# A decoder kernel on one core: rope angles moved, the shared expert without a zero partner, a fourth first-half job, output stores over two queues

**Profile.** The page is one execution under the profiler, slowest core; times in us unless marked ns, Lnnn a source line. Parts: engine busy times, 40 slices in busy tenths (PEclk is TensorE's granted clock), DMA queues, the critical chain, the costliest instruction groups (busy, mean ns, idle before and its releaser), DMA issues.

```text
span 913.7 us, 16503 instructions
## 1 busy us (share of the span) xinstructions
PE 808.3 (88%) x5619; PEld 538.5 (59%) x5626; DVE 657.3 (72%) x1388; ACT 552.0 (60%) x1735; POOL 302.4 (33%) x266
## 2 busy tenths in 40 slices
PE   5998886659999288868999999999799999999997
PEld 4777675428877276625677777677444444444443
DVE  5774677858986499449999999796566665665554
ACT  3777764247776176736877878777444444445552
POOL 2111345730000776137545555451212222222210
PEclk9999987578999699979999999999999999999999
DMA  8970001245996221010000000002144444444421
GB/s 303 405 312 2 2 25 36 76 138 205 333 318 217 87 70 42 1 55 1 1 1 1 1 2 1 1 1 77 54 131 122 121 121 121 120 119 113 116 77 46
DMA packets 36176, 90.82 MB, mean 99 GB/s; under 512 B 6534, under 2 KB 9353, under 8 KB 35722
## 3 DMA queue, kind: packets, MB, share of 16 engines
q1 hardware_dynamic: 32314, 81.43, 27.4%
q0 software_dynamic: 3072, 8.30, 2.9%
q10 hardware_dynamic: 720, 0.20, 0.1%
HBM read 67.71 MB, written 22.29 MB: 99 GB/s over the span
## 4 chain that ended last, share of the span: by engine, by line
PE 46%; DVE 5%; ACT 2%; issue 1%; POOL 1%; DMA 1%; DVEq 0%; SPq 0%; ACTq 0%
PE xpr L1643 9%; PE xps L1643 9%; PE xpr L1541 7%; PE xpt L1658 5%; PE xpo L1658 4%; PE xpo L1588 4%; PE xpo L1578 3%; PE xps L1556 2%; PE xpt L1598 1%; PE xpt L1564 1%; DVE xqr L1848 1%; POOL xsr L1220 1%; DVE xt L1834 1%; DVE xqr L1831 1%; DVE xmx L1853 0%
## 5 line engine op out<-in xcount | busy, mean ns | idle before, releaser
L1235 POOL TENSOR_TENSOR m1ws<-rows,m1ws 128x768 f16<-128x768 f32 x32 | 52.5, 1642 | 185.0 <-ACT rows L1497 168.6
L1375 ACT ACTIVATE xsq<-xt 128x512 f16<-128x512 f32 x66 | 41.5, 629 | 111.2 <-DVE xt L1934 108.4
L1643 PE MATMUL xps<-red,m1ws 128*128 128x512 f16 x384 | 89.5, 383 | 2.6 <-DVE xt L1934 2.6
L1643 PE MATMUL xpr<-red,m1ws 128*128 128x512 f16 x384 | 88.1, 379 | 1.4 <-DVE xt L1934 1.4
L1215 POOL TENSOR_TENSOR xqr<-xqr,xt 128x512 f32<-128x512 f32 x48 | 66.1, 1379 | 53.4 <-DVE xt L1834 53.0
L1938 DVE TENSOR_TENSOR xsq<-xt,xsq 128x512 f16<-128x512 f32 x66 | 46.7, 707 | 45.6 <-ACT xsq L1375 45.5
L2073 POOL DMA_INDIRECT rows<-slots_out,slot x32 | 33.2, 1037 | 113.7 <-DMA slots_out<-rows 105.5
L1643 PEld LDWEIGHTS xps<-red,m1ws 128*128 128x128 f16 x384 | 37.8, 99 | 49.0 <-issue 5.0
L1643 PEld LDWEIGHTS xpr<-red,m1ws 128*128 128x128 f16 x384 | 37.5, 98 | 46.2 <-issue 1.6
L1312 ACT ACTIVATE xsq<-xpr 128x128 f32<-128x128 f32 x192 | 50.5, 283 | 16.0 <-PE xpr L1541 15.8
L1541 PE MATMUL xpr<-xparts,xhs 128*128 128x512 f16 x192 | 50.1, 401 | 5.6 <-DVE xt L1834 3.9
(11 more groups left out here) (317 smaller groups left out, 2079.0 us busy)
## 6 DMA issues: line engine op xcount, KB each, us to landing
rows<-in_m_w SPq DMA_DIRECT2D x33, 384.0 KB, 4.3
slots_in<-m0h SPq DMA_DIRECT2D x1, 8192.0 KB, 26.7
m0rg<-in_m_wgu SPq DMA_DIRECT2D x16, 512.0 KB, 5.4
rows<-slots_in SPq DMA_DIRECT2D x32, 256.0 KB, 4.3
slots_out<-rows SPq DMA_DIRECT2D x32, 256.0 KB, 3.9
ang<-wt_dram SPq DMA_DIRECT2D x20, 256.0 KB, 3.9
turns<-wt_dram SPq DMA_DIRECT2D x20, 256.0 KB, 3.9
red<-wt_dram SPq DMA_DIRECT2D x20, 256.0 KB, 3.8
```

Of the source, the lines that this page charges most:

```text
L1235: pool.tensor_tensor(split_of(p, u)[:, 1, :], raw[:, u, :], split_of(p, u)[:, 0, :], ALU.subtract).then_inc(prep_ok, 1)
L1643: ins = pe.matmul(bank, part(p, u, sw, c, which), hx[:, sh, c, CH * q:CH * q + CH], start=(i == 0), stop=(i == 5))
```

**Timings so far.**

| | us |
|---|---|
| median of 3 runs | 915.04 (912.35, 915.04, 918.42) |
| the profiled execution | 915.45 |
| its span, first to last instruction | 913.7 |
| PE busy | 808.3 (88%) |
| DVE busy | 657.3 (72%) |
| ACT busy | 552.0 (60%) |
| POOL busy | 302.4 (33%) |

**Computes.**

```python
x = x + _L0_attn_ref(_layernorm(x), ...)                    # 16 heads, bias
x = x + _L0_xattn_ref(_layernorm(x), ctx_2048, mask, ...)
x = x + _L0_ffn_ref(_layernorm(x), ...)                     # 32 experts, top 4, capacity, and a shared expert
x = x + _L1_attn_ref(_layernorm(x), w_qkv, w_o)             # causal
x = x + _L1_xattn_ref(_layernorm(x), ctx_2048, ..., pos_BxS2, itok)   # rope, 16 heads of 128, 4 key heads
x = x + _L1_ffn_ref(_layernorm(x), ...)

def _L1_ffn_ref(h, gate_w, gu_w, dp_w, sh_gate_w, sh_up_w, sh_down_w, sh_gate1_w):
    E, I, TOP_K = 64, 64, 8
    logits = x @ gate_w.T
    topv, topi = jax.lax.top_k(logits, TOP_K)
    rw = jax.nn.softmax(topv, axis=-1)
    W = jnp.zeros((N, E)).at[jnp.arange(N)[:, None], topi].set(rw)
    gu = jnp.einsum('nh,eih->nei', x, gu_w)
    inter = jax.nn.silu(gu[..., :I]) * gu[..., I:]
    out = jnp.einsum('nei,ehi->nh', inter * W[:, :, None], dp_w)
    sh_out = (jax.nn.silu(x @ sh_gate_w.T) * (x @ sh_up_w.T)) @ sh_down_w.T
    return out + jax.nn.sigmoid(x @ sh_gate1_w.T) * sh_out
```

**Patch.** Four edits.

1. rope.angles leaves the start of moe_slots and stands in attention16's end, behind the shared expert's first shared_low_part.
2. The shared expert's pair has gate and up of the one expert in a single set of columns (6 multiplications on PE in place of 12), silu, weigh, times_up and act_low on 64 partitions, and its high and low part stacked on 128 partitions, so that down takes 4 multiplications in place of 6. Both of its first products stand ahead of the down step of the job before.
3. Four pairs instead of three have their first-half jobs first: jobs 0 to 3 are pairs 0 to 3 on the first token half, jobs 4 to 6 are pairs 0 to 2 on the second, job 7 is pair 3 on the second. Pair 3's weights are split earlier (prep_high(3), low_part(3)), its shares are loaded once its first half is there, and the order on PE, ACT and DVE is changed to match.
4. The stores of the 8 output tiles alternate between SP and ACT.

A memset of the share matrix's last column on POOL goes; that column is written by the copy beside it. The core of the diff:

```diff
@@ attention16, vector
                 for q in range(NCH):
                     route.slots.shared_times(dve, q)
                     route.slots.shared_low_part(dve, q)
+                    if q == 0:
+                        C["rope"].angles(dve)
@@ moe_slots, vector
         g_low(0)
         g_low(1)
-        rope.angles(dve)
         x_low(0)
         x_low(1)
@@ attention_and_experts
         def early(j):
-            return j % NR, j % NR, j // NR, j % 2
+            q = j // (NR + 1)
+            p = j - q * (NR + 1)
+            return p, p % NR, q, j % 2
+        out_rows = out.rearrange("(n p) d -> p n d", p=P)
+        def store(eng, n):
+            eng.wait_ge(add_x, n + 1)
+            eng.dma_start(out_rows[:, n, :], x[:, n, :]).then_inc(out_ok, 16)
@@ sync
+                    sp.wait_ge(sw_ok, 1)
+                    load_b(NR, 0, cols, b_first[NR])
             for p in range(NR):
-                sp.wait_ge(sw_ok, NR + p + 1)
-                load_b(p + NR, p, slice(0, B * S), b_in[p])
+                sp.wait_ge(sw_ok, NR + p + 2)
+                load_b(p + NR, p, slice(0 if p else CH, B * S), b_in[p])
...
-            for n in range(NT):
-                sp.wait_ge(add_x, n + 1)
-                sp.dma_start(out_rows[:, n, :], x[:, n, :]).then_inc(out_ok, 16)
+            for n in range(0, NT, 2):
+                store(sp, n)
@@ gpsimd
             low_part(2)
+            low_part(3, 0)
             route_root(7)
             route_low(6)
             route_low(7)
-            low_part(3, 0)
@@ scalar
             act_high(0, 0)
+            prep_high(3)
+            act_high(1, 1)
             logits_out(5)
             route_rows(6)
+            silu(2, 0)
             route_rows(7)
             logits_out(6)
             logits_out(7)
-            act_high(1, 1)
+            act_high(2, 0)
             route_exps(1)
-            silu(2, 0)
+            silu(3, 1)
             shares_out(1)
...
+            for n in range(1, NT, 2):
+                store(act, n)
@@ tensor, hidden and down
+                if is_shared(p):
+                    i = 0
+                    for c in range(DC):
+                        for sw, sh in PASSES:
+                            ins = pe.matmul(p_g[k], split_of(p, u)[:, sw, P * c:P * c + P], hx[:, sh, c, CH * q:CH * q + CH], start=(i == 0), stop=(i == 5))
+                            i += 1
+                    ins.then_inc(g_ok, 1)
+                    return
...
+                if is_shared(p):
+                    pe.wait_ge(al_ok, j + 1)
+                    for c in range(DC):
+                        for sw in range(2):
+                            ins = pe.matmul(p_y[c][q][:, :], split_of(p, u)[:, sw, D + P * c:D + P * c + P], ap[:, k, 0, :],
+                                            start=False, stop=(sw == 1), skip_group_check=True)
+                    ins.then_inc(y_ok, 1)
+                    return
@@ tensor, order
             logits(6)
             logits(7)
+            hidden(3, *early(3))
             down(0, *early(0))
-            hidden(3, *early(3))
+            down(1, *early(1))
             turn_shares(1)
             hidden(4, *early(4))
-            down(1, *early(1))
+            down(2, *early(2))
             hidden(5, *early(5))
-            down(2, *early(2))
             down(3, *early(3))
...
             def pair(p, u, r):
-                hidden(p * 2 + 1, p, u, 1, 1)
-                down(p * 2, p, u, 0, 0)
+                if not is_shared(p):
+                    hidden(p * 2 + 1, p, u, 1, 1)
+                down(p * 2, *(early(p * 2) if type(p) is int and p == NR else (p, u, 0, 0)))
                 if is_pair(p + 1):
                     hidden(p * 2 + 2, p + 1, (u + 1) % NR, 0, 0)
+                    if is_shared(p + 1):
+                        hidden(p * 2 + 3, p + 1, (u + 1) % NR, 1, 1)
                 down(p * 2 + 1, p, u, 1, 1)
@@ vector, order
+            weigh(1, (b_first[1], 32), 1, 0, 1)
+            times_up(1, 1)
+            act_low(0, 0)
             residual(7)
             route_stats(7)
-            act_low(0, 0)
+            act_low(1, 1)
             route_norm(7)
-            weigh(1, (b_first[1], 32), 1, 0, 1)
-            times_up(1, 1)
+            weigh(2, (b_first[2], 32), 2, 0, 0)
+            times_up(2, 0)
             highest(1)
             others(1)
             shares(1)
-            act_low(1, 1)
-            weigh(2, (b_first[2], 32), 2, 0, 0)
-            times_up(2, 0)
-            weigh(3, (b_in[0], 32), 0, 1, 1)
+            act_low(2, 0)
+            weigh(3, (b_first[3], 32), 0, 0, 1)
             times_up(3, 1)
```

More of the change, by code:

```diff
@@ L1096, in attention_and_experts @@
         b_in = [m.sem(f"m1_b_in{u}") for u in range(NR)]
-        b_first = [m.sem(f"m1_b_first{u}") for u in range(NR)]
+        b_first = [m.sem(f"m1_b_first{p}") for p in range(NR + 1)]
         (gate_in, high_ok1, prep_ok, rstat_ok, rvar_ok, rroot_ok, rn_ok, rlow_ok, top_ok, rex_ok, rstep, W_ok, stored,
@@ L1129, in is_pair, with is_shared @@
             return type(p) is not int or p < NPAIR
+        def is_shared(p):
+            return type(p) is int and p == NPAIR - 1
+        UPPER = slice(64, 128)
         (stat_ok, var_ok, rstd_ok, hn_ok, ctx_ok, r_ok, sq_ok, rope_ok, v_out, add_ok, ms_ok, sr_ok,
@@ L1235, in low_part @@
                 pool.tensor_tensor(split_of(p, u)[:, 1, :], raw[:, u, :], split_of(p, u)[:, 0, :], ALU.subtract).then_inc(prep_ok, 1)
-            pool.memset(W[:, :, E1 + 1:WROWS], 0.0).then_inc(W_ok, 1)
             for n in range(-3, 6):
@@ L1372, in act_high @@
                 act.wait_ge(act_ok, j + 1)
-                if type(j) is int and 2 <= j < 2 * NR:
+                if type(j) is int and 2 <= j <= 2 * NR:
                     act.wait_ge(y_ok, j - 1)
@@ L1471, in _ @@
             logits_out(7)
-            act_high(1, 1)
+            act_high(2, 0)
             route_exps(1)
-            silu(2, 0)
+            silu(3, 1)
             shares_out(1)
-            act_high(2, 0)
-            silu(3, 1)
+            act_high(3, 1)
             silu(4, 0)
-            prep_high(3)
-            act_high(3, 1)
             silu(5, 1)
@@ L1484, in _ @@
             silu(6, 0)
+            act_high(6, 0)
             prep_high(4)
@@ L1488, in pair @@
                 u2 = (u + 2) % NR
-                act_high(p * 2, 0)
+                if is_shared(p):
+                    shared_silu(p * 2 + 1, 1)
+                    shared_act_high(p * 2, 0)
+                    shared_act_high(p * 2 + 1, 1)
+                    return
+                third = type(p) is int and p == NR
+                if not third:
+                    act_high(p * 2, 0)
+                else:
+                    silu(p * 2 + 1, 1)
                 if is_pair(p + 2):
                     act.wait_ge(w_in[u2], (r + (u > 0)) * 16 + 16)
-                    act.wait_ge(y_ok, p * 2)
+                    act.wait_ge(y_ok, p * 2 + third)
                     act.activation(ws[:, u2, 0, :], raw[:, u2, :], ACT.Copy, scale=W_UP)
-                silu(p * 2 + 1, 1)
+                if not third:
+                    silu(p * 2 + 1, 1)
                 act_high(p * 2 + 1, 1)
@@ L1498, in pair @@
                 if is_pair(p + 1):
-                    silu(p * 2 + 2, 0)
+                    (shared_silu if is_shared(p + 1) else silu)(p * 2 + 2, 0)
             over_pairs(act, pair)
@@ L1647, in down @@
             def down(j, p, u, q, k):
-                first, last = (type(p) is int and p == i for i in (0, NPAIR - 1))
+                if is_shared(p):
+                    pe.wait_ge(al_ok, j + 1)
[4 more added lines that the diff above has]
+                    ins.then_inc(y_ok, 1)
+                    return
+                first = type(p) is int and p == 0
                 if type(j) is int and j == 0:
@@ L1651, in down @@
                     pe.wait_ge(o_out, 4 * NT)
-                elif type(j) is int and j == NR:
+                elif type(j) is int and j == NR + 1:
                     copied(pe, "W", 1)
@@ L1658, in down @@
                         ins = pe.matmul(p_y[c][q][:, :], split_of(p, u)[:, sw, GU + P * c:GU + P * c + P], ap[:, k, sa, :],
-                                        start=(first and i == 0), stop=(last and i == 2), skip_group_check=True)
+                                        start=(first and i == 0), stop=False, skip_group_check=True)
                 ins.then_inc(y_ok, 1)
@@ L2029, in _ @@
             act_low(5, 1)
-            weigh(6, (b_in[0], 64), 0, 0, 0)
+            weigh(6, (b_in[2], 32), 2, 1, 0)
             times_up(6, 0)
             def pair(p, u, r):
+                if is_shared(p):
+                    shared_weigh(p * 2 + 1, (b_in[u], r * 32 + 32), u, 1, 1)
+                    shared_act_low(p * 2, 0)
+                    shared_times_up(p * 2 + 1, 1)
+                    shared_act_low(p * 2 + 1, 1)
+                    return
                 act_low(p * 2, 0)
```

50 lines of the change are left out of this document (33 added, 17 removed).

**Effect.** Change in run time: -1.0%.

The changed kernel took 906.38 us (median of four runs, 905.26 to 908.60), the kernel before beside it 915.17 (four runs, 912.35 to 918.42). The ratio is 0.9898, with a 95% interval of 0.9863 to 0.9932: faster by 1.0%, which by medians is 8.8 us and by the ratio 9.3 (6.2 to 12.5). 904.0 had been forecast, in a range of 900.5 to 909.5.

What follows compares the result with a forecast made beforehand. PE was taken to bound the dense experts and nearly the first experts, with waits for single chains between. Terms 6.1 + 2.1 + 2.3 + 0.8 = 11.3 off 915.45 gave 904.15, stated as 904.0; range 900.5 to 909.5.

Steps and rivals of the forecast that it cites:

- A: Start of the sparse experts: moving the angles strip gains 6.1 us, 3.26 from the strip and 2.83 from the clock.
- B: First dense jobs: a fourth first-half job gains 2.1 us, between 1.5 and 3.6, though act_high(2) delays the exponentials.
- C: Shared pair at the end: the chain through ACT and DVE sets the end, and the edit gains 2.3 us.
- D: Stores at the end: issuing four of eight on ACT gains 0.8 us, between 0.2 and 0.95.
- first rival: First sparse experts: the clock falls all the same, so the angles gain only 3.3 us; 907.0 us, 15%.
- fourth rival: Angles strip's new place: strip and scatters hinder each other, 1.3 us lost; 905.5 us, 7%.
- the cover that I named: Ahead of the sparse experts: slot loads were waiting for PE, so about 2 us of delay are covered.
- a job's pace of 3.885 us in the loop as before: Sign in the dense experts' loop: each job still takes 3.885 us, as from job 8 to job 63 before.
- third rival: First dense jobs: exponentials are not held up and PE has no gap, gaining 6.9 us there; 899.4 us, 7%.
- the two other prices that it named: Shared pair: gain of 4 us if instructions on 64 partitions took half as long, 1.5 if they cost more.
- second rival: First sparse experts: transfers set the pace, so an earlier PE runs into the stores; 907.0 to 908.6 us, 13%.
- fifth rival: Causal attention: the clock falls to 0.74, costing 11.3 us, and the gain is gone; below that slower; 4%.

Runs made afterwards that it cites:

- w_starts: Changed kernel plus dummy transpositions on PE in waits around the first turnings of the causal attention and the second cross-attention; 904.06 us, ratio 0.9880.
- c_ts: Changed kernel with the angles strip's last instruction, a tensor_scalar, done four times instead of once; 908.19 us, run once.
- a_exps: Changed kernel with one line moved on ACT: the second half's exponentials ahead of act_high(2); 900.81 us, ratio 0.9829 to the kernel before.
- s_angles: Kernel before with only the angles strip moved; 911.62 us against 915.53, ratio 0.9953.

**Why the prediction was right.**

**Term by term**, profile against profile: A 6.08 (forecast 6.1); B 2.09 (2.1); C 2.23 (2.3); D 0.71 (0.8). Together 11.1. Against them in this pair of profiles: start 0.9, sparse experts 0.5, causal attention 2.4, loop 0.4, which leaves the 6.9. The loop belongs to the change; whether the causal attention does is open (below).

**A.** The split was right too: 3.27 for the strip (forecast 3.26), 2.81 for the clock (2.83). The first rival (the clock falls all the same) did not come up in any of seven profiles with the strip moved. That the new place costs nothing was right to the hundredth: the 12.32 us from PE's second shared multiplications to the turning are the same in every profile but w_starts (12.94) and those with the longer strips. Of the whole, 4.3 us (2.7 to 5.9) was seen where 6.1 was forecast; that local microseconds count in full afterwards is the step that the runs leave open. The fourth rival's mechanism is there, at 1.3 us of scatter time (0.14 + 1.14), and the cover that I named hid it. The Trainium skill's page "SBUF — State Buffer" (Who interferes with whom) has it that tensor_scalar in its two-port mode blocks a DMA of GpSimd. The trace agrees in the main: the scatters of 2.11, 2.10 and 1.68 us end 0.12 us behind one, only that of 1.42 us in c_ts ends later (0.85). Of tensor_tensor this section of the Trainium skill says that it contends with GpSimd's reads, and infers that it spares the writing of descriptors. Here scatters took 1.84 and 1.49 us beside it in place of 0.97, so a scatter as a whole is not spared, and the measurement decides; which read or write was held up no run shows. The 3100 ns that this page of the Trainium skill gives for such a DMA did not appear: the longest took 2.11 us.

**B.** The step that carried it, that act_high(2) holds up the exponentials, was right to 0.1 us in place and in size: table load 5.25 us behind the last logits (forecast 653.9 - 648.67 = 5.2; the 4.7 among its signs fits the time from the logits' end, which was 4.62), a gap of 3.07 (3.2), half clock behind it costing 1.69 more than 2.75 (1.5). Two things I had not seen. Half clock behind the gap comes in some runs only, in the old order as in the new, so the loss belongs on both sides or on neither; here both profiles had it, and their difference stays 2.1. And "a job's pace of 3.885 us in the loop as before" failed for one job: in the changed kernel job 9 to job 10 takes 4.22, with PE waiting 0.17 for DVE's low part (681.12), so B is 1.7 in the end. Two sums of the prediction are a little off: the loss of before is 4.13 - 2.75 = 1.38 and not 1.54, and its own steps from 657.5 on add up to job 8 at 674.8 to 675.3 and not 675.0 to 675.5. The third rival's price was B 6.9, 4.8 above the forecast; a_exps, which realises it, is 3.9 us better than the changed kernel in the first jobs.

**C.** The chain through DVE was laid out rightly: last down at T + 11.03 (forecast 11.0). On 64 partitions DVE's instructions took 0.69 us and ACT's copy 0.63, as on 128, which settles the two other prices that it named (4 and 1.5).

**D.** Near at 0.71. The page "DMA: Bandwidth & Descriptors" of the Trainium skill (Issuing engines are not separate DMA queues) says that a second issuer saves only issue time, usually small beside the transfer. The trace agrees that it is issue time, but here it was 0.71 of the last 4.02 us, where the prediction took "small" for 0.2: eight issues of 0.47 us one behind another are slower than the adds.

**The second rival** (transfers set the first experts' pace) did not come up: 97.2 us against 96.8, and no wait for slot loads in the changed kernel.

**The fifth rival** (clock in the causal attention) was right in kind and small: 0.84 in place of 0.86, 2.4 us. Whether the change has a part in it is open. With the strip at its old place all seven profiles have 85.1 or 85.2 us; with the strip moved two of seven have 85.2 (s_angles, a_exps), the others 85.5 to 87.5, two of these with dummies ahead of the stage. So it doesn't always come, but it was seen only with the first edit, and could be where a part of its 6.1 us goes.

What bounds the kernel was read a little low: L1643 and L1658 are 27 of the chain's 46%, more than half. The sum of the terms, less 0.4 for the loop, is 10.7 us; the whole gave 8.8 by medians and 9.3 (6.2 to 12.5) by the ratio, and the four edits alone 4.3 + 0.5 + 2.7 + 0.5 = 8.0. The forecast of 904.0 was 2.4 too low, within its range. The four local mechanisms are shown; that their sum reaches the whole is not, since the whole is known to some 3 us only.

**What to carry to other kernels.**

Cut two profiles at the same events and compare stretches: that shows terms of 0.8 us which a dozen timed runs cannot show. When a copy is moved ahead of a chain of work on one engine, ask what the copy itself waits for; ahead of the exponentials it cost 3.9 us, or 2.5 where the clock stayed up, and one line gives them back. A microsecond of idle TensorE filled with dummy work is no microsecond won: of 2.8 us at one place 0.2 or 2.6 were seen in the whole, and no sure gain or a loss with those at the others.

**What was unexpected of the hardware.**

- The clock behind a gap varies from run to run with the same instructions: 4.13, 4.44 or 2.75 us for the hidden behind gaps of 2.6 to 3.1 us, 85.1 to 87.5 us for the causal attention, 252.0 or 253.9 for the cross-attention (granted clock 0.988 or 0.978). The page "TensorE: Matmul & The Clock Gate" of the Trainium skill (Part 1) calls the warm-up at a kernel's start run-variable; behind gaps within the kernel the trace agrees. The twelve runs of s_angles lie between 907.65 and 914.13; how much of that is the clock was not measured run by run.
- Up to the first turning of slots the seven profiled runs with no edit ahead of it took 198.2 to 201.8 us.
- Scatters issued by GpSimd are slowed by long VectorE instructions of either kind, by 0.5 to 1.1 us each where they lay beside one.
